# One chunk of an attention kernel: last chunk by batch on partition halves, its scores copied by ScalarE, its maxima subtracted by GpSimd, and a logarithm ahead of two exponentials

**Profile.** The page is one execution under the profiler, slowest core; times in us unless marked ns, Lnnn a source line. Parts: engine busy times, 40 slices in busy tenths (PEclk is TensorE's granted clock), DMA queues, the critical chain, the costliest instruction groups (busy, mean ns, idle before and its releaser), DMA issues.

```text
span 44.8 us, 1388 instructions; the slowest of 8 cores (44.0 to 44.8 us)
## 1 busy us (share of the span) xinstructions
PE 40.2 (90%) x566; PEld 30.6 (68%) x566; DVE 27.8 (62%) x76; ACT 20.4 (46%) x39; POOL 18.4 (41%) x45
## 2 busy tenths in 40 slices
PE   0999899999999997999999999999998899999500
PEld 0999785666999985749888538433797776786300
DVE  1780614206972969898596999998995990000800
ACT  0730272085700004279008599994968885004000
POOL 3994006990049976000899708000069900000000
PEclk9999999999999999999999999999999999999999
DMA  0199999999999989899999995200000000000061
GB/s 0 16 253 272 130 284 297 293 303 284 287 301 343 362 307 352 284 343 339 343 322 276 231 214 179 106 24 0 0 0 0 0 15 0 0 0 0 0 233 60
DMA packets 3397, 7.89 MB, mean 176 GB/s; under 512 B 384, under 2 KB 1536, under 8 KB 3392
## 3 DMA queue, kind: packets, MB, share of 16 engines
q1 hardware_dynamic: 3168, 7.59, 57.5%
q10 hardware_dynamic: 224, 0.23, 1.7%
HBM read 7.49 MB, written 0.33 MB: 175 GB/s over the span
## 4 chain that ended last, share of the span: by engine, by line
PE 75%; DMA 9%; ACT 5%; DVE 2%; issue 2%; DVEq 1%
PE ps L332 13%; DMA xq<-in_xq 9%; PE ps L355 7%; PE ps L392 6%; PE ps L340 5%; PE ps L400 5%; PE ps L416 5%; PE ps L442 5%; PE ps L498 5%; PE ps L366 4%; PE ps L387 3%; PE ps L452 2%; PE ps L428 2%; ACT pT L690 2%; ACT pT L623 2%; PE ps L459 2%
## 5 line engine op out<-in xcount | busy, mean ns | idle before, releaser
L332 PE MATMUL ps<-xq,wq 128*128 128x256 f32 (+1 forms) x18 | 5.7, 458 | 0.1
L906 POOL TENSOR_TENSOR s<-s,m_g 128x616 f32<-128x616 f32 (+1 forms) x4 | 3.8, 992 | 3.9 <-ACT s L612 3.9
L504 PE MATMUL ps<-zeros 128*128 128x64 bf16 x76 | 4.2, 242 | 1.1 <-DVE zeros L760 1.1
L332 PEld LDWEIGHTS ps<-xq,wq 128*128 128x128 f32 (+1 forms) x18 | 3.5, 217 | 2.1 <-issue 1.5
L504 PEld LDWEIGHTS ps<-zeros 128*128 128x128 bf16 x76 | 4.1, 132 | 1.1 <-DVE zeros L760 1.1
L623 ACT ACTIVATE pT<-ps 128x1024 f32<-128x1024 f32 x4 | 3.9, 1017 | 0.5 <-PE ps L442 0.5
L752 DVE TENSOR_TENSOR res<-ps,xb 128x160 f32<-128x160 f32 (+1 forms) x3 | 1.0, 374 | 4.5 <-PE ps L498 4.5
L758 DVE COPY wkh<-wk 128x256 f32<-128x256 f32 x8 | 2.7, 391 | 1.6 <-DMA wk<-in_wk 1.5
L606 ACT ACTIVATE qs<-ps,half_of 128x256 f32<-128x256 f32 x6 | 2.4, 474 | 2.6 <-PE ps L332 2.6
L355 PE MATMUL ps<-cc,wkh 128*128 128x154 f32 (+1 forms) x24 | 3.5, 296 | 0.0
L355 PEld LDWEIGHTS ps<-cc,wkh 128*128 128x128 f32 (+1 forms) x24 | 3.2, 172 | 0.2
(11 more groups left out here) (104 smaller groups left out, 87.3 us busy)
## 6 DMA issues: line engine op xcount, KB each, us to landing
wks<-in_wks SPq DMA_DIRECT2D x2, 640.0 KB, 10.0
wv<-in_wv SPq DMA_DIRECT2D x2, 640.0 KB, 14.8
wvs<-in_wvs SPq DMA_DIRECT2D x2, 640.0 KB, 14.4
wk<-in_wk SPq DMA_DIRECT2D x4, 256.0 KB, 8.5
xq<-in_xq SPq DMA_DIRECT2D x2, 288.0 KB, 4.6
cc<-in_cc SPq DMA_DIRECT2D x1, 512.0 KB, 6.8
wo<-in_wo SPq DMA_DIRECT2D x2, 160.0 KB
xn<-in_xn SPq DMA_DIRECT2D x1, 320.0 KB, 14.7
```

The source lines that it names most:

```text
L332: mm = nc.tensor.matmul(turned_at(c), wq[rows, k, c * 128:(c + 1) * 128], xq[k][:, 0:T2], start=(k == 0), stop=(k == 1))
L504: nc.tensor.matmul(ps[:, 7, 0:WARM], zeros[:, :], zeros[:, 0:WARM], start=True, stop=True)
L906: nc.gpsimd.tensor_tensor(of_group(s_1[:, n - 2, :, :], g), of_group(s_1[:, n - 2, :, :], g), over_keys(m_g, n, g), ALU.add).then_inc(s_su ...
```

**Old kernel.**

| what | value |
|---|---|
| time, median of 3 runs | 48.39 us (46.77 to 52.47) |
| the profiled execution's own time | 46.71 us |
| span of the profiled core (slowest of 8) | 44.8 us |
| PE busy | 40.2 us (90%) |
| DVE busy | 27.8 us (62%) |
| ACT busy | 20.4 us (46%) |
| POOL busy | 18.4 us (41%) |
| PE's share of the chain that ended last | 75% |

**Computes.**

```python
q = _heads(hidden_states @ to_q_w)                       # (16, 128, 320) @ (320, 320)
h_txt = _sdpa(q, _heads(ehs_txt @ to_k_w), _heads(ehs_txt @ to_v_w))
h_obj = _sdpa(q, _heads(ehs_obj @ to_k_object_w), _heads(ehs_obj @ to_v_object_w))
h_oth = _sdpa(q, _heads(ehs_oth @ to_k_others_w), _heads(ehs_oth @ to_v_others_w))
h_ip = _sdpa(q, _heads(ehs_ip @ to_k_ip_w), _heads(ehs_ip @ to_v_ip_w))
out = (_merge(h_txt) + _merge(h_obj) + _merge(h_oth) + _merge(h_ip)) @ to_out_w + to_out_b
out = out + residual                                     # _sdpa: softmax(q k^T / 4) v
```

**Modification.** The last chunk's queries, keys and scores are laid out with batch 0 on partitions 0 to 63 and batch 1 on 64 to 127, in place of text keys on the lower half and image keys on the upper. ScalarE copies the scores of the last chunk to SBUF, VectorE takes the maxima from that copy, and GpSimd subtracts them, after its subtractions for units 3 and 2. The logarithm of the sums goes ahead of chunk 0's exponentials on ScalarE, and one copy of values goes behind them. Some PSUM banks are assigned anew. Cut out of the diff are declarations and the views that follow from the new layout.

```diff
@@ -206,19 +210,22 @@
             return ps[:, first:first + 2, :]
 
         def turned_at(c):
-            return ps[:, 3 + c, 0:T2]
+            return ps[:, 3 + c, 0:T2 if c < 2 else S]
 
         def keys_at(c):
             return ps[:, (6, 7, 4)[c], 0:T2]
 
         def scores_at(n):
-            return pair_of((0, 2, 6, 0, 6)[n])
+            return pair_of((0, 2, 0, 6)[n])
+
+        def last_scores_at(b):
+            return pair_of((0, 2)[b])
 
-        last_image_scores = pair_of(2)
-        ks_at, ks_turned, small_at = (ps[:, n, :] for n in (5, 5, 1))
+        ks_at, ks_turned, small_at = (ps[:, n, :] for n in (5, 5, 6))
...
@@ -243,9 +249,9 @@
         def score_blocks(n, g=None):
 
             first, width = (0, N_BIG) if g is None else GROUPS[g]
+            if n == 4:
+                return view(last_scores_at(0)[:, 0, first:], (2 * S, 2 * EB), (1, width))
             at = scores_at(n)
-            if n == 4 and g == 1:
-                at, first = last_image_scores, 0
             return view(at[:, 0, first:], (S, 2 * EB), (1, width))
...
         def _(pe):
             def project_queries(k, c):
                 rows = slice(0, XC[k])
-                mm = nc.tensor.matmul(turned_at(c), wq[rows, k, c * 128:(c + 1) * 128], xq[k][:, 0:T2],
-                                      start=(k == 0), stop=(k == 1))
+                if c == 2:
+                    for b in range(B):
+                        mm = nc.tensor.matmul(turned_at(2)[b * 64:b * 64 + XC[2], :], wq[rows, k, 256:C],
+                                              xq[k][:, b * S:(b + 1) * S], start=(k == 0), stop=(k == 1))
+                else:
+                    mm = nc.tensor.matmul(turned_at(c), wq[rows, k, c * 128:(c + 1) * 128], xq[k][:, 0:T2],
+                                          start=(k == 0), stop=(k == 1))
                 if k == 1:
                     mm.then_inc(turned[c], 1)
...
             def last_keys():
-                for k in range(KC):
-                    text_step(2, k)
-                    image_step(2, k)
+                for g, (first, n) in enumerate(GROUPS):
+                    for k in range(KC):
+                        for b in range(B):
+                            at = g * B * N_TXT + b * n
+                            mm = nc.tensor.matmul(keys_at(2)[b * 64:b * 64 + XC[2], first:first + n], k_weights(g, k, 2),
+                                                  cT[:, k, at:at + n], start=(k == 0), stop=(k == KC - 1))
+                mm.then_inc(k_done[2], 1)
...
             def small_keys():
-                for c in range(NC):
-                    mm = nc.tensor.matmul(ks_turned[0:XC[c], c * B * N_SML:(c + 1) * B * N_SML],
-                                          ks_part[:, c * 128:c * 128 + XC[c]], sel_k[:, :], start=True, stop=True)
+                for c in range(2):
+                    nc.tensor.matmul(ks_turned[:, c * B * N_SML:(c + 1) * B * N_SML],
+                                     ks_part[:, c * 128:(c + 1) * 128], sel_k[:, :], start=True, stop=True)
+                for b in range(B):
+                    mm = nc.tensor.matmul(ks_turned[b * 64:b * 64 + XC[2], 2 * B * N_SML:(2 * B + 1) * N_SML],
+                                          ks_part[:, 256:C], sel_k[:, b * N_SML:(b + 1) * N_SML], start=True, stop=True)
                 mm.then_inc(k_small_done, 1)
 
             def small_scores():
-                for c in range(NC):
+                for c in range(2):
                     for b in range(B):
-                        keys = k_small[:, c * B + b, :, :] if c < 2 else k_small2[:, b, :, :]
                         to = view(small_at[:, c * BLOCK + b:], (B * HP, N_SML), (B, HP))
-                        mm = nc.tensor.matmul(to, qu[c][:, b, :], keys, start=True, stop=True)
+                        nc.tensor.matmul(to, qu[c][:, b, :], k_small[:, c * B + b, :, :], start=True, stop=True)
+                mm = nc.tensor.matmul(small_at[:, 2 * BLOCK:3 * BLOCK], qu[2][:, :], k_small2[:, :, :].rearrange("p n h -> p (n h)"),
+                                      start=True, stop=True)
                 mm.then_inc(s_small, 1)
...
             def last_scores():
                 for e in range(2):
-                    for b in range(B):
-                        i = e * B + b
-                        for j in range(2):
-                            for at, g in ((scores_at(4), 0), (last_image_scores, 1)):
-                                rows, n = strip_of(g, j), GROUPS[g][1]
-                                mm = nc.tensor.matmul(at[:, j, i * S:i * S + n], qs[2][rows, i, :], kn[rows, b, 0:n],
-                                                      start=True, stop=True)
+                    for j in range(2):
+                        for b in range(B):
+                            rows = strip_of(b, j)
+                            mm = nc.tensor.matmul(last_scores_at(b)[:, j, e * 2 * S:e * 2 * S + N_BIG], qs[2][rows, e, :],
+                                                  kn[rows, :], start=True, stop=True)
                 mm.then_inc(s_done[4], 1)
...
-            pe.wait_ge(sub_small, 1)
-            pe.wait_ge(sub_2, 1)
+            pe.wait_ge(last_out, 1)
             pe.wait_ge(kp_set, 1)
             turned_scores_of(0)
...
             turned_out(1)
             turned_out(2)
             act.wait_ge(k_done[2], 1)
-            for g in range(2):
-                rows, n = slice(g * XC[2], (g + 1) * XC[2]), GROUPS[g][1]
-                nc.scalar.activation(kn[rows, :, 0:n], keys_at(2)[rows].rearrange("p (b t) -> p b t", b=B)[:, :, 0:n],
-                                     ACT.Copy).then_inc(k_out[2], 1)
+            nc.scalar.activation(kn[:, :], keys_at(2)[:, 0:N_BIG], ACT.Copy).then_inc(k_out[2], 1)
...
             scores_out(3)
+            act.wait_ge(s_done[4], 1)
+            nc.scalar.activation(p_2[:, :, :], score_blocks(4), ACT.Copy).then_inc(last_out, 1)
             first_exponentials(3)
             act.wait_ge(max_small, 1)
             act.wait_ge(q_cleared, 1)
@@ -659,21 +673,21 @@
             first_exponentials(2)
             act.wait_ge(sub_small, 1)
             nc.scalar.activation(p_small[:, :], p_small[:, :], ACT.Exp, scale=SCALE).then_inc(exp_small, 1)
-            act.wait_ge(cleared, 1)
-            act.wait_ge(va_done, 1)
-            values_out(va_at, 1, slice(64, 128), va_out)
             act.wait_ge(vs_done, 1)
             nc.scalar.activation(vs_part[:, :], vs_at, ACT.Copy).then_inc(vs_out, 1)
             act.wait_ge(sub_2, 2)
             nc.scalar.activation(p_2[:, :, :].rearrange("p i k -> p (i k)"), p_2[:, :, :].rearrange("p i k -> p (i k)"),
                                  ACT.Exp, scale=SCALE).then_inc(exp_2, 1)
-            exponentials(0)
-            exponentials(1)
             for n in range(2):
                 act.wait_ge(s_sum[n], 2)
             act.wait_ge(sum_small, 1)
             nc.scalar.activation(view(z_g[:, 0, 1, 0, :], (NC * 2 * HP * B, 2), (1, 2 * HP * B)),
                                  view(z_g[:, 0, 1, 0, :], (NC * 2 * HP * B, 2), (1, 2 * HP * B)), ACT.Ln).then_inc(z_log, 1)
+            exponentials(0)
+            exponentials(1)
+            act.wait_ge(cleared, 1)
+            act.wait_ge(va_done, 1)
+            values_out(va_at, 1, slice(64, 128), va_out)
             act.wait_ge(vb_done, 1)
             act.wait_ge(va_out, 1)
             values_out(vb_at, 1, slice(0, N_TXT), vb_out)
@@ -738,9 +752,6 @@
...
@@ -802,28 +813,23 @@
             dve.wait_ge(k_small_done, 1)
             nc.vector.tensor_tensor(k_small[:, :, :, :], view(ks_turned, (N_SML, 2 * B), (1, N_SML), (0, HP)),
                                     view(id_block[:, :], (0, 2 * B), (0, N_SML), (1, HP)), ALU.mult).then_inc(k_small_out, 1)
-            nc.vector.tensor_tensor(k_small2[:, :, :, :],
-                                    view(ks_turned[0:XC[2], 2 * B * N_SML:], (N_SML, B), (1, N_SML), (0, HP)),
-                                    view(id_block[0:XC[2], :], (0, B), (0, N_SML), (1, HP)), ALU.mult).then_inc(k_small_out, 1)
-            dve.wait_ge(s_done[4], 1)
-            maxima_of(4, [score_blocks(4, g) for g in range(2)])
+            dve.wait_ge(rest_cleared, 1)
+            nc.vector.tensor_tensor(k_small2[:, :, 0:HP], view(ks_turned[:, 2 * B * N_SML:], (1, N_SML), (0, HP)),
+                                    view(id_block[:, :], (0, N_SML), (1, HP)), ALU.mult).then_inc(k_small_out, 1)
             for c in range(2):
                 for e in range(2):
                     nc.vector.scalar_tensor_tensor(kx[:, e, c, :, N_BIG:S], view(ks_turned[:, c * B * N_SML:], (N_SML, B), (1, N_SML)),
                                                    half_of[:, e:e + 1], ind[:, e, :, N_BIG:S],
                                                    ALU.mult, ALU.add).then_inc(small_keys_set, 1)
+            dve.wait_ge(last_out, 1)
+            maxima_of(4, [of_group(p_2, g) for g in range(2)])
             dve.wait_ge(s_small, 1)
```

(55 more changed lines are left out.)

**Predicted.** TensorE was taken to bound 20 to 34 us, then GpSimd and ScalarE; TensorE's saved 0.5 and 0.2 us make 0.7, of which about 0.5 reaches the end: 46.4 us, 0.4 to 0.5 under the lowest before, range 45.7 to 48.0.

**After the run.** The edit saved 1.4% of the run time.

| | median of 20 runs | lowest | ratio to before (95% interval) |
|---|---|---|---|
| before | 46.94 us | 46.47 us | |
| after | 46.46 us | 45.79 us | 0.986 (0.983 to 0.990) |

The change makes the kernel 1.4% faster, 0.65 us (0.0139 x 46.94). The ratio leaves out executions in which a core was disturbed, so it differs from the 0.48 us between the medians of all 20, and since the profiled execution of the kernel after is such a one (48.18 us, core 2 at a mean granted clock of 0.963), I read its core 1, at clock 1.000, against core 1 of before. Their spans are 44.0 and 44.8 us.

The account below looks back on a forecast made before the run.

Parts of the forecast that it names:

- TensorE saves 0.5 and 0.2 us, on its path: Last chunk's scores, 16 products to 8, save about 0.5 us; small scores, six to five, another 0.2 us.
- the 0.7: TensorE's forecast saving before chunk 1's exponentials: second scores ready 0.7 us earlier, near 33.0.
- What TensorE saves counts until another engine takes over: From 20 to 34 us TensorE sets the end; its savings before chunk 1's exponentials at 33.72 count until another engine limits.
- The projections' own savings count as nothing, since VectorE's maxima gate what follows: TensorE's savings in the projections were counted as nothing, because VectorE's maxima hold back what comes next.
- GpSimd ends near 28.4, the logarithm near 28.7, chunk 0's exponentials near 30.6: GpSimd's subtractions from 21.43 (3.84, then 1.92), copy 0.2, sums 0.59 and 0.39; logarithm waits for these; exponentials take 1.92.
- ScalarE is free for chunk 1's exponentials near 33.1 to 33.3: After chunk 0's exponentials, one values copy (a third of 1.35) and 2.0 us more free ScalarE, instead of waiting until 33.72.
- The tail behind is unchanged: What follows the start of chunk 1's exponentials was claimed to stay as it was.
- About 0.5 us reaches the end: Of TensorE's 0.7 us, about 0.5 was to shorten the kernel, with GpSimd and ScalarE as the new limit.
- ScalarE's sum: ScalarE's forecast work from chunk 0's exponentials, near 30.6, to chunk 1's: a third of 1.35, then 2.0 us.
- The forecast of no change beyond 2%: Whole kernel: a time within 2% of before was given chance 0.74, faster 0.17, slower 0.09.
- The way to slower: GpSimd runs longer beside VectorE, and the extra copy delays ScalarE: GpSimd's late chain and a 1 us ScalarE copy start the logarithm 1.5 us later: about 47.7 us; slower by over 2%: 0.09.

**Why the prediction was right, and what it missed.**

The main cause first. The kernel became 1.4% faster because three parts work on one wait, the one for the logarithm of chunk 1's sums, which chunk 1's second scores need. TensorE makes fewer products, VectorE has no subtractions ahead of its sums, and ScalarE takes the logarithm before two exponentials of 0.96 us each. The logarithm starts 7.03 us after GpSimd's first subtraction instead of 8.88, and chunk 1's exponentials 0.83 us sooner. Each part taken back alone takes back all or most of the gain. With the logarithm late the ratio to the kernel before is 0.997 (0.991 to 1.003); with the subtraction on VectorE it is 1.012 (1.006 to 1.018); with the old number of products for the last and the small scores it is 1.000 (0.994 to 1.005), though there the trace still ends 0.25 us sooner than before. The early logarithm put alone into the kernel before makes it 1.1% slower.

- **TensorE saves 0.5 and 0.2 us, on its path.** The last chunk's scores went from 1.12 to 0.72 us, 0.1 less than forecast. From the first small score to the next values' product it was 1.52 us (22.87 to 24.39) and is 1.11 (22.41 to 23.52), twice the forecast. That makes 0.8 us, close to the 0.7, by two errors of opposite sign. The reasoning, that 16 narrow products are paid by their number, holds: when the scores were formed twice, 16 products of 120 columns took 1.17 us, and 16 of 77 or 43 columns had taken 1.12. The Trainium skill, TensorEngine Tiling (Array Packing), section Instruction Overhead, says that each product carries a fixed overhead; the two durations agree.
- **What TensorE saves counts until another engine takes over.** This was incomplete. It took the saving to reach the end by itself. In the kernel before, the rows made with the logarithm were finished at 31.15 us and TensorE took them at 31.20, so it could gain 0.05 us there before waiting for them. With the logarithm late, TensorE was idle 0.35 us for its rows and 0.48 us for a copy that ScalarE made late in that order, and no gain could be measured. The prediction did not name the early logarithm as the condition.
- **The projections' own savings count as nothing, since VectorE's maxima gate what follows.** The outcome was right, the reason was not. TensorE ended the query projections at 9.89 us on average over seven of the eight cores, 10.44 before, and then waited 0.53 us, 0.04 before, for VectorE's copies of key weights that come by DMA. GpSimd's first subtraction began no sooner, at 21.24 us on average against 20.99, and on core 1 the chain leads to it through TensorE and ScalarE's copy of scores, not through VectorE's maxima.
- **GpSimd ends near 28.4, the logarithm near 28.7, chunk 0's exponentials near 30.6.** GpSimd ended at 28.26, the logarithm at 28.64 and the exponentials, which begin at 28.54 under its last part, at 30.46. The times came out, but the link did not. The prediction had the logarithm wait for GpSimd's small sums; on the chain it stands behind ScalarE's exponential of the last chunk, 1.00 us that the sum does not name. That exponential and GpSimd's sums (0.59 and 0.39 us) both start when the last subtraction ends, at 27.2 us, and end 0.01 us apart, at 28.27 and 28.26. That the term held is luck. GpSimd's subtraction for the last chunk took 1.94 us where 1.92 was taken from unit 2's and 3's.
- **ScalarE is free for chunk 1's exponentials near 33.1 to 33.3.** It was at 32.77, 0.3 to 0.5 us sooner. 0.14 us of that was already there at the end of chunk 0's exponentials. From there to chunk 1's it took 2.31 us where 2.45 was summed, another 0.14; and the range began 0.05 above what the terms gave.
- **The tail behind is unchanged.** This missed. On core 1 chunk 1's exponentials start 0.95 us sooner and the span ends 0.8 us sooner; from GpSimd's start, medians over cores, 0.83 and 0.72. Before, TensorE's turn of the last chunk's probabilities waited for the first of chunk 1's exponentials. After, that exponential ends at 33.79, but TensorE, which could not spread the inverse sums before they were ready at 32.87, is busy with that until 34.09, and turns the probabilities then. A new link, the inverse of the sums, took back some of what came early.
- **About 0.5 us reaches the end.** It was 0.65 us by the times. A little too much in ScalarE's sum and a tail that was not quite passed on had opposite signs. The forecast of no change beyond 2%, at 46.4 us, met 46.46. That the two are so near is in part luck: the 46.4 was taken as 0.4 to 0.5 us under 46.8, the lowest times known of the kernel before, where the lowest times of 20 executions each, 46.47 and 45.79 us, are 0.68 apart.
- **The way to slower: GpSimd runs longer beside VectorE, and the extra copy delays ScalarE.** GpSimd did not run longer: 1.94 us. VectorE's sums beside it took 2.32 us, in both kernels. The copy of the last scores took 0.99 us of ScalarE at 21.15, where it had been idle: its wait before the first exponential behind the copy went from 2.05 to 1.19 us, and that exponential began at 23.33 instead of 23.41. The Trainium skill, SBUF — State Buffer, section Who interferes with whom, says that VectorE's sums over one tensor never contend with GpSimd and that an instruction of VectorE with two inputs in SBUF contends with one of GpSimd that reads SBUF. The sums agree; for the second half see the last section.

What stays open: with the new layout and copy alone the times were 0.9% slower, although the median core's span was unchanged; the slowest core was late, and in the profile it had waited 1.76 us for key weights. Whether the new layout makes these waits, or only brings TensorE to them sooner, no run separates. And with only the last scores formed twice, the trace showed 0.3 us, the median core's span 0.1 us and the times nothing.

**What to carry to other kernels.**

When several engines work close to the path's end, a saving on one becomes a wait on the next: look for the value that all of them feed (here a small logarithm of 0.26 us), and ask for each of its inputs when it would be ready. A small operation that another engine waits for belongs ahead of long ones on its engine, but only once its inputs are there; moved forward without that, it blocks the long ones behind it (1.23 us here). Compare profiles from an event behind the loads, not by the span of one slowest core, and look at the stretch ahead of that event by itself.

**What the runs showed of the hardware.**

- VectorE's subtraction of 128x344 from the SBUF copy took 0.92 us where GpSimd was subtracting during its first 0.55 us. The larger one of 128x616 took 0.79 us, with GpSimd idle for its first 0.44 us, and GpSimd's pair sums that then began under it took 0.79 us instead of 0.59. From PSUM, in the kernel before with the logarithm early, VectorE's 128x344 took 0.51 us and 128x616 0.79, with GpSimd idle for the first. That a VectorE instruction with two SBUF inputs contends with GpSimd's reads, as the Trainium skill says in SBUF — State Buffer, section Who interferes with whom, agrees with these numbers; no run changed the place of the operand alone, and the larger subtraction took 0.79 us from either place.
- From GpSimd's first subtraction on, the cores of one execution agree to a few hundredths of a microsecond in the logarithm's start (7.03 or 7.04 on all eight after the change), whereas that subtraction itself starts at 20.59 to 21.84 us on the cores other than core 2. Most of the spread between cores lies in the first 21 us. In that stretch TensorE waited for the copies of key weights for no time on four of these cores and for 0.96 to 1.40 us on the other three.
